# Building the routing's one-hot tables for eight pairs at once with broadcast instructions

### What is the reference?

```python
# first layer, on x (4096 x 512)
scores = softmax((x @ wt.T + repeat(cond @ wg.T, S)) / 2)
topk_w, topk_idx = top_k(scores, 2);  topk_w = topk_w / (topk_w.sum(-1) + 1e-20)
y_all = einsum('etm,emh->eth', leaky(x @ w_gate) * (x @ w_up), w_down)   # M = 256
y = (y_all[topk_idx] * topk_w).sum(1)
y = y + leaky(x @ sw_gate) * (x @ sw_up) @ sw_down                       # shared experts, SM = 512
# second layer, on y
topw, sel = top_k(y @ Wg.T, 2);  topw = softmax(topw)
z = einsum('bsd,eod->bseo', y, We) + be
out = x + (z * weights of the two chosen experts).sum over experts
```

### What does the change do?

For each chunk the loop over eight pairs, with one tensor_scalar for hot_lo and one for hot_hi (compare and multiply in one instruction), is replaced by three tensor_tensor instructions over the chunk. The operands are broadcast: the row of numbers over the eight pairs, and the pairs' values along the row. The multiplication by the token's number is an instruction of its own, in place on hot_hi, and the comparison ahead of it is waited for. What TensorE reads and when it is told are the same.

```diff
-                        for q in range(CHUNK):
-                            pair_at = c * CHUNK + q
-                            j = pair_at % tiles
-                            ts(r.hot_lo[:, c % 2, q, :], lane[:, :], lo[:, pair_at:pair_at + 1], None, ALU.is_equal)
-                            ins = ts(r.hot_hi[:, c % 2, q, :], slot_tile[:, 0:R_EVEN[n]], hi[:, pair_at:pair_at + 1],
-                                     token[:, j:j + 1], ALU.is_equal, ALU.mult)
-                        ins.then_inc(r_hot_made[n], 1)
+                        pairs = slice(c * CHUNK, (c + 1) * CHUNK)
+                        first_tile = c * CHUNK % tiles
+                        chunk_lo, chunk_hi = [P, CHUNK, P], [P, CHUNK, R_EVEN[n]]
+                        tt(r.hot_lo[:, c % 2, :, :], lane[:, :].unsqueeze(1).to_broadcast(chunk_lo),
+                           lo[:, pairs].unsqueeze(2).to_broadcast(chunk_lo), ALU.is_equal)
+                        after(tt(r.hot_hi[:, c % 2, :, :], slot_tile[:, 0:R_EVEN[n]].unsqueeze(1).to_broadcast(chunk_hi),
+                                 hi[:, pairs].unsqueeze(2).to_broadcast(chunk_hi), ALU.is_equal))
+                        tt(r.hot_hi[:, c % 2, :, :], r.hot_hi[:, c % 2, :, :].bitcast(F32),
+                           token[:, first_tile:first_tile + CHUNK].unsqueeze(2).to_broadcast(chunk_hi),
+                           ALU.mult).then_inc(r_hot_made[n], 1)
```

### What does the profiler show before the change?

The page is one execution under the profiler, slowest core; times in us unless marked ns, Lnnn a source line. Parts: engine busy times, 40 slices in busy tenths (PEclk is TensorE's granted clock), DMA queues, the critical chain, the costliest instruction groups (busy, mean ns, idle before and its releaser), DMA issues.

```text
span 1143.5 us, 20551 instructions
## 1 busy us (share of the span) xinstructions
PE 1031.3 (90%) x5242; PEld 837.2 (73%) x5243; DVE 686.4 (60%) x1358; ACT 394.3 (34%) x739; POOL 353.2 (31%) x523
## 2 busy tenths in 40 slices
PE   7997979989999999999989999999799999999900
PEld 5676757767887777877767888888687887888700
DVE  5669842266666666666666644677566644566434
ACT  4412212255555555555562222332311111111100
POOL 0104120132222222222204651111333335767175
PEclk9998889989999999999999999999999999999955
DMA  9402153225343334333427885443645457999787
GB/s 319 179 19 93 65 171 133 92 71 171 108 110 102 102 108 110 98 104 110 107 94 244 306 279 156 140 146 121 230 151 154 147 163 225 321 321 314 264 264 232
DMA packets 96376, 189.96 MB, mean 166 GB/s; under 512 B 10232, under 2 KB 30712, under 8 KB 96200
## 3 DMA queue, kind: packets, MB, share of 16 engines
q1 hardware_dynamic: 69912, 104.65, 25.9%
q0 software_dynamic: 24400, 81.02, 25.5%
q10 hardware_dynamic: 2016, 3.67, 0.9%
HBM read 129.27 MB, written 60.03 MB: 166 GB/s over the span
## 4 chain that ended last, share of the span: by engine, by line
PE 81%; DVE 7%; DMA 5%; issue 3%; POOL 2%; ACT 2%; SPq 0%; POOLq 0%; DVEq 0%; ACTq 0%
PE ps_gu L1000 32%; PE ps_o L1000 24%; PE ps_o L1113 9%; PE ps_xT L919 5%; PE ps_hT L919 3%; PE ps_gu L919 2%; DMA fin_z<-ffn_slots,token_col 2%; PE ps_yT L919 2%; DVE r_hot_lo L1790 1%; DMA rows<-in_x 1%; POOL fin_z L763 1%; DVE r_hot_hi L1791 1%; PE ps_r L1157 1%; PE ps_o L948 1%; PE ps_yT L1157 1%
## 5 line engine op out<-in xcount | busy, mean ns | idle before, releaser
L1000 PE MATMUL ps_o<-ffn_w,rows_T 128*128 x936 | 237.3, 402 | 3.2 <-DVE rows_T L1806 1.8
L1000 PE MATMUL ps_gu<-gu_w,rows_T 128*128 x852 | 219.0, 406 | 0.2 <-issue 0.2
L1000 PEld LDWEIGHTS ps_o<-ffn_w,rows_T 128*128 128x128 f32 x936 | 170.6, 189 | 40.1 <-issue 4.8
L1000 PEld LDWEIGHTS ps_gu<-gu_w,rows_T 128*128 128x128 f32 x852 | 157.2, 190 | 39.2 <-issue 6.5
L1000 PE MATMUL ps_gu<-sh_w,rows_T 128*128 128x512 f32 x576 | 149.5, 410 | 0.5 <-DVE s_hid L1822 0.5
L1871 DVE TENSOR_TENSOR down_hl<-down_w,down_hl 128x512 fp32r<-128x512 f32 x142 | 98.3, 693 | 69.4 <-ACT down_hl L1332 69.4
L770 POOL COPY cols<-idx 128x1 uint32 (+1 forms) x149 | 28.8, 193 | 327.4 <-PE ps_xT L919 282.0
L1000 PEld LDWEIGHTS ps_gu<-sh_w,rows_T 128*128 128x128 f32 x576 | 108.3, 194 | 23.8 <-issue 0.7
L1113 PE MATMUL ps_o<-down_hl,hid_T 128*128 128x512 f32 x426 | 118.6, 414 | 3.3 <-DVE down_hl L1871 3.2
L1332 ACT ACTIVATE rows_T<-ps_xT 128x512 fp32r<-128x512 f32 x134 | 79.4, 593 | 112.3 <-PE ps_xT L919 112.3
L1995 DVE TENSOR_TENSOR res<-ps_o,bias 128x512 f32<-128x512 f32 x78 | 53.9, 691 | 85.8 <-PE ps_o L1000 71.0
(11 more groups left out here) (181 smaller groups left out, 1326.5 us busy)
## 6 DMA issues: line engine op xcount, KB each, us to landing
ffn_slots<-res SPq DMA_DIRECT2D x78, 256.0 KB, 2.2
cond_slots<-res SPq DMA_DIRECT2D x71, 256.0 KB, 3.7
x_in<-in_x SPq DMA_DIRECT2D x8, 1024.0 KB, 8.0
we_raw<-in_L_ffn_We SPq DMA_DIRECT2D x32, 256.0 KB, 4.4
out<-fin_o SPq DMA_DIRECT2D x32, 256.0 KB, 4.1
p_rows<-res SPq DMA_DIRECT2D x16, 256.0 KB, 2.0
down_w<-in_L_cond_w_down POOLq DMA_DIRECT2D x4, 1024.0 KB, 6.1
c_p<-p_rows SPq DMA_DIRECT2D x16, 256.0 KB, 5.1
```

The costliest lines, as they stand in the source:

```text
L1000: ins = pe.matmul(dst, lhs(l, c), rhs(r, c), start=n == 0, stop=n == len(steps) - 1)
```

### What were the times without the change?

| | |
|---|---|
| median of 3 runs | 1148.71 us (1148.2 to 1152.93) |
| the profiled execution's own time | 1145.54 us |
| its span | 1143.5 us |
| TensorE (PE) busy | 1031.3 us, 90% |
| VectorE (DVE) busy | 686.4 us, 60% |
| ScalarE (ACT) busy | 394.3 us, 34% |
| GpSimd (POOL) busy | 353.2 us, 31% |
| chain that ended last | PE 81%, DVE 7%, DMA 5% |
| granted TensorE clock from 85 to 115 / 115 to 145 / 760 to 800 us | 0.83 / 0.89 / 1.00 |
| TensorE busy in the same stretches | 22.4 of 30 / 27.8 of 30 / 39.6 of 40 us |

### What was predicted before the run?

TensorE was taken as the bound, with 9.8 us of table waits exposed in the first routing; waits -7.3 us and about 1 us of clock took 1148.7 to 1140.5 us, range 1135 to 1147.5.

### Faster or slower?

The kernel now needs 1.1% less time.

The changed kernel takes 1135.14 us (median of 6 runs, 1132.75 to 1139.43); the kernel before, in the same comparison, 1148.45 us (6 runs, 1144.58 to 1152.93). The ratio is 0.9889, 95% interval 0.9864 to 0.9913: faster by over 0.5%. The traces differ by less than the medians do: the profiled executions took 1145.54 us (before) and 1136.27 us (after), 9.3 us apart.

A forecast was written before the change was run, and what follows sets the result against it.

The forecast's parts named there:

- The cost of the broadcast instructions: VectorE's table chunks: hot_lo 1.2 us, each hot_hi pass 0.75 us; 2.7 us a chunk in the first routing, 0.7 less.
- Where chunk 1 falls against the stall: First routing: chunk 1's last instruction begins at 100.3 to 100.9 us, before GpSimd's 101.5, done near 101.5 instead of 107.
- The long wait: TensorE's 6.6 us wait for chunk 1's tables in the first routing, forecast to shrink by 5 us.
- The case of GpSimd starting first: First routing: long wait stays, gain some 2.5 us (1146 us); inside the half per cent, an outcome given 0.37 overall.
- The other two waits: TensorE's first and third waits for tables in the first routing, forecast to shrink by 1.0 and 1.3 us.
- The clock: TensorE's granted clock, 0.83 to 0.89 in the first routing, may give 1 us more.
- The later routings give nothing: Routings at 762 to 776 and up to 908 us: VectorE time freed, but gain 0, since TensorE is 99% busy.
- The total: Whole kernel: 8.2 us taken off 1148.7 us gives 1140.5 us; faster by over 0.5% given 0.58.
- the 0.6 us set aside for this in the forecast: First routing, chunk 1: up to 0.6 us of disturbance of VectorE by DMA issues, on top of 2.7 us.

### Why was the prediction right, and where it fell short?

The main cause of the measured gain is shown. GpSimd subtracts weights in four instructions of 4.6 us, and VectorE's table instructions stood still while one ran. Before, the second struck the chunk that TensorE stood waiting for, a wait of 6.6 us. With three instructions a chunk takes 2.7 us in place of 3.4, chunk 1 is complete 0.8 us before GpSimd starts, and the wait is 1.5 us. That is 5.1 of the 7.6 us that TensorE waits less for tables, and the stage that holds those waits, from GpSimd's first subtraction to the first turning of gathered rows, is 9 us shorter (73.3 to 64.1 us). With the old tables and GpSimd's instruction merely held back until chunk 1 was made, the wait was 2.2 us and the kernel took 0.9954 of its time [0.9936, 0.9971]. With the new tables and 2 us of repeated table work in chunk 1, the stall was back (4.93 us), the wait 7.7 us and the ratio to the kernel before 0.9963 [0.9942, 0.9984], against 0.9914 [0.9883, 0.9945] with 1.2 us of repeated work, which just missed the stall; the waits in the traces show the step more sharply than these times.

- **The cost of the broadcast instructions.** Worked out from other tensor_tensor instructions as 0.16 us plus 1.03 ns an element: 1.2 us for 1024 elements, 0.75 us for 576. Measured 1.22 and 0.75 us: right. The Trainium skill, VectorE: DVE Perf Modes, the section on the TRN2 errata, gives (N + 151) / 0.96 ns for an fp32 tensor_tensor add, from which an estimate is 1.22 us for 1024 elements and 0.76 us for 576; the trace agrees, for comparisons and a multiplication with broadcast operands. Sixteen short instructions lost to three long ones although the long ones go over hot_hi twice: a pair of short ones cost 0.42 us for 200 elements, 2.1 ns an element, where a chunk of long ones cost 2.67 us for 1600, 1.7 ns an element. Most of a short one is time that does not depend on its size (0.31 us for 72 elements, 0.30 us for 40).
- **Where chunk 1 falls against the stall.** The last instruction of chunk 1 was forecast to start at 100.3 to 100.9 us, before GpSimd's; it started at 100.31 us, GpSimd's at 101.88: right, and it was the step with the most at stake. The long wait fell by 5.1 us, forecast 5. The case of GpSimd starting first was priced at a gain of 2.5 us; with repeated table work that brought it about, the kernel took some 4 us less than before (ratio 0.9963).
- **The other two waits.** TensorE waited for tables twice more, and the forecast was -1.0 and -1.3 us. The first went from 0.97 us to none, the third from 2.24 to 0.73 us: right. Together the waits fell by 7.6 us, forecast 7.3.
- **The clock.** TensorE ran slowly behind its waits, and 1 us was forecast from a higher granted clock there. The eight matmuls and the product behind the long wait took 1.92 and 7.83 us before, 1.92 and 8.11 us after; those behind the third wait 1.92 and 7.93 us before, 1.08 and 7.38 us after. Together that is 1.1 us less, as forecast, but the agreement is that of one execution. With the new tables in the first routing alone, and the same waits of 1.5 and 0.73 us, the four took 16.9 us in place of 18.5, which is 2.7 us less than before; with one table of chunk 1 made twice, and a wait of 2.75 us, they took 15.4 us. Against the first trace of the kernel before the term was thus 1 to 4 us, and the length of the wait alone did not decide it.
- **The later routings give nothing.** The forecast placed the second routing's tables at 762 to 776 us; they were made from 762 to 800 us. Its reason was that TensorE is 99% busy there: it was busy 39.6 of the 40 us from 760 to 800, and all of 880 to 910 us beside the third, and it waited for no table of either. Behind the first routing the two traces take 977.3 and 977.2 us, which bears the forecast out. With the new tables in the first routing alone the ratio was 0.9896 [0.9863, 0.9929], against 0.9889 for the whole change, so the times leave a few us open.
- **The total.** Here the prediction fell short. Its terms were 7.3 and 1 us, together 8.3 (it subtracted 8.2). They fit the 9 us between the traces, but were taken off the median of 1148.7 us, to give 1140.5 us, and the median came out at 1135.14 us, 0.14 us inside the range: with so narrow a margin it was luck that the range held it. The step that fell short is to take one execution as the usual one, for the clock term and for the whole sum. The traced execution of the kernel before took 1145.5 us at a mean granted clock of 0.957, where the median of 23 further launches was 1148.8 us at 0.955; that of the changed kernel took 1136.3 us at 0.960, where the median of its six launches was 1135.1 us at 0.962. So the one was quicker than any of those 23 launches and the other slightly longer than usual. Two more traces of the unchanged kernel showed the same waits of 9.8 us; one of them took 1148.2 us, with TensorE's granted clock at 0.83 from 787 to 837 us in place of 1.00 and 982.5 us from the first turning of gathered rows to the end in place of 977.3.

What stays open: the medians are 13.3 us apart, the traces 9.0. The changed kernel's timed runs mostly lay at 1133 to 1136 us, the kernel before at 1145 to 1153 us. The fall of the late clock came in kernels with either kind of table in the later routings (0.83 with the old ones, 0.86 with the new ones), so the change does not rule it out; whether it makes it rarer no run here tells. The second routing's tables are built just ahead of that stretch (753 to 790 us after, 762 to 800 us before), so a link cannot be excluded.

One stall of the same kind stayed on the path of the gathers, in both kernels. GpSimd's fourth subtraction meets the first instruction behind the tables, a tensor_tensor of 576 elements that leads to the gathers; it took 4.26 us in both traces, where one of that size takes 0.75 us. It lies on the chain that ends with TensorE waiting 8.0 and 7.3 us for the first gathered rows. An estimate from these lengths is 3.5 us still to be had; no run tried it. After (the trace before has the same at 150.26 and 151.24 us):

```profile
142.17 4.62 POOL L749 TENSOR_TENSOR gu_w<-gu_raw,gu_w 128x2048 fp32r<-128x2048 f32 x1 [20.31 <-ACT gu_w L1332]
```

```profile
143.15 4.26 DVE L1799 TENSOR_TENSOR r_past<-lane,r_end 128x576 f32<-128x576 f32 x1
```

### What carries over to other kernels?

Here VectorE's table instructions stood still for up to 5 us beside one long elementwise instruction of GpSimd, both working in SBUF. Before counting what a faster VectorE saves, look where those stalls fall against the waits of the critical engine. The stall's new place was worth 5.1 us of TensorE's waits, the other two waits 2.5 us, and two lines that held GpSimd back for one chunk made the kernel 5.3 us faster without touching the tables. When a trace carries the sum, set it against that execution's own time, and widen the range by what the timed runs spread.

### What did the runs show of the hardware?

- **Who is stopped.** Instructions with all operands in SBUF were stopped for the length of GpSimd's: 4.72 and 4.59 us for a tensor_scalar of 0.3 us, 5.04 us for a tensor_tensor of 0.76 us. Instructions that read PSUM ran through (0.69 and 0.22 us); the timeline of the changed kernel:

```profile
117.25 4.61 POOL L749 TENSOR_TENSOR gu_w<-gu_raw,gu_w 128x2048 fp32r<-128x2048 f32 x1 [9.00 <-ACT gu_w L1332]
117.68 0.69 DVE L1809 TENSOR_TENSOR rows_T<-ps_xT,rows_T 128x512 fp32r<-128x512 f32 x1 [2.08 <-ACT rows_T L1332]
118.29 0.22 DVE L1689 TENSOR_TENSOR r_idx_sum<-r_idx_sum,ps_r 128x72 f32<-128x72 f32 x1
118.43 4.52 DVE L1790 TENSOR_TENSOR r_hot_lo<-lane,r_lof 128x1024 fp32r<-128x1024 f32 x1
```

  The Trainium skill, SBUF — State Buffer, section "SBUF: two separate sides", tells of one pair of ports that VectorE and GpSimd share as an exclusive lock, held for a whole instruction by whichever starts first; a VectorE instruction takes it in a two-port mode, or with two SBUF inputs against a GpSimd instruction that reads SBUF. The traces agree in both directions: with one table of chunk 1 made twice, VectorE's last instruction started 0.31 us ahead and ran through in 0.76 us, and GpSimd's took 4.87 us in place of about 4.6. In which mode the tensor_scalars ran, no run here shows. Recorded starts that lie very close do not tell who is stopped: in the kernel before, both stopped tensor_scalars start 0.04 and 0.06 us ahead of GpSimd's instruction, while the VectorE instruction ahead of each still ran 0.04 and 0.02 us past that start.
- **DMA issues on GpSimd disturb one kind and not the other.** While GpSimd issued its loads, tensor_scalar instructions of 0.28 and 0.31 us took up to 0.48 and 0.60 us (before, 98.1 to 99.3 us):

```profile
98.12 0.48 DVE L1790 TENSOR_SCALAR r_hot_lo<-lane,r_lof 128x128 fp32r<-128x128 f32 x1
...
98.57 0.76 POOL L741 DMA_DIRECT2D gu_raw<-in_L_cond_w_up  x1
98.74 0.60 DVE L1791 TENSOR_SCALAR r_hot_hi<-lane,r_hif,token 128x72 fp32r<-128x72 f32 x1
```

  In the changed kernel the broadcast tensor_tensor at 98.40 us, beside the same issues, took its plain 1.21 us, and the next 0.74 us; the 0.6 us set aside for this in the forecast was not needed. The same section of the Trainium skill's SBUF — State Buffer says that a VectorE instruction with two SBUF inputs contends only with a GpSimd instruction that reads SBUF, which would fit if issuing a load reads no SBUF; no run here shows that, or separates it from other reasons.
- **A late fall of the clock that comes and goes.** The granted clock from 787 to 837 us was 1.00 in four traces and 0.83 to 0.90 in four, with the same kernel on both sides, and TensorE busy 42.7 to 44.9 of the 50 us in all of them. With 0.83 the kernel before took 5 us longer behind the first turning of gathered rows. What tips it was not tried.
